# A weight split moved ahead of two layernorms, and memsets released earlier, in a six-part transformer block

## What was changed

The last step of `dve_output` also does its split, if there is a unit to split ahead. It does so in two of its calls: the one after the first cross-attention (unit 19) and the one after the second (unit 57). The causal stage, which did these two splits behind its layernorm, no longer does them. GpSimd's memsets in the causal stages and in the second cross-attention wait for the last add to x of the stage before (`s.x_added.at(before)`) instead of for the end of the layernorm.

```diff
         def dve_output(u0, per, ahead, upto, banks):
-
             for u in range(2 * per):
                 if u % per == per - 1:
                     dve.wait_ge(*s.unit_read.at(u0 + u + 1))
                     for t in range(TT):
                         dve_add_to_x(u // per, t, banks[TT * (u // per) + t])
-                if u0 + u + ahead < upto and u < 2 * per - 1:
+                if u0 + u + ahead < upto:
                     dve_split(u0 + u + ahead)
...
                 dve_layernorm(norm, [xn[:, t, :] for t in range(TT)])
-                dve_split(u_q + (3 if ahead == 4 else 1))
                 for i in range(KT // 2):
                     dve.wait_ge(*f.xnT_high_set.at(i + 1))
...
             def gpsimd_program():
                 wait_pool()
-                pool.wait_ge(*s.xn_set.at(norm))
+                pool.wait_ge(*s.x_added.at(before))
                 pool.memset(qz[:], 0.0).then_inc(*f.zeroed.up())
...
-                pool.wait_ge(*s.xn_set.at(4))
+                pool.wait_ge(*s.x_added.at(before))
                 pool.memset(ones[:], 1.0).then_inc(*f.ones_set.up())
                 for k in k_rows:
                     pool.wait_ge(*f.ones_set.now())
```

## The computation

```python
def _layernorm(x, axis=-1, eps=1e-05):
    m = jnp.mean(x, axis=axis, keepdims=True)
    v = jnp.var(x, axis=axis, keepdims=True)
    return (x - m) / jnp.sqrt(v + eps)

x = x + _L0_xattn_ref(_layernorm(x), ctx_4096, L0_xattn_Wq, L0_xattn_Wk, L0_xattn_Wv, L0_xattn_Wo)
x = x + _L0_attn_ref(_layernorm(x), L0_attn_w_q, L0_attn_w_k, L0_attn_w_v, L0_attn_w_out)
x = x + _L0_ffn_ref(_layernorm(x), L0_ffn_route_w, L0_ffn_A, L0_ffn_Bw)
x = x + _L1_xattn_ref(_layernorm(x), ctx_4096, ctx_4096, L1_xattn_Wq, L1_xattn_Wk, L1_xattn_Wv, L1_xattn_Wo)
x = x + _L1_attn_ref(_layernorm(x), L1_attn_Wq, L1_attn_Wk, L1_attn_Wv, L1_attn_Wo, L1_attn_cos, L1_attn_sin)
x = x + _L1_ffn_ref(_layernorm(x), L1_ffn_rmsnorm_weight, L1_ffn_Wg, L1_ffn_Wu, L1_ffn_Wd)
```

## Where the time went without the edit

| | |
|---|---|
| median of 3 runs | 2098.5 us (2097.11 to 2100.36) |
| profiled execution | 2098.5 us, span 2097.2 us |
| PE busy | 1925.6 us (92%) |
| PEld busy | 1414.5 us (67%) |
| DVE busy | 1277.0 us (61%) |
| ACT busy | 860.2 us (41%) |
| POOL busy | 547.3 us (26%) |
| mean granted TensorE clock | 0.962 |
| chain that ended last | PE 79%, DVE 11%, DMA 4%, ACT 3%, issue 3% |

### Profiler output for the unedited kernel

How to read it: one execution, slowest core, us unless ns; L and a number is a source line. 1 busy time by engine, 2 the same in 40 slices (tenths; PEclk the granted TensorE clock), 3 DMA queues, 4 the chain that set the end, 5 groups by cost and what they waited for, 6 DMA issues and landing times.

```text
span 2097.2 us, 29620 instructions
## 1 busy us (share of the span) xinstructions
PE 1925.6 (92%) x11932; PEld 1414.5 (67%) x11932; DVE 1277.0 (61%) x1590; ACT 860.2 (41%) x1409; POOL 547.3 (26%) x264
## 2 busy tenths in 40 slices
PE   7899999999997999999998997779999999988977
PEld 5799999999996778787777875423333333366833
DVE  3445445454444788888876754567777775266455
ACT  2211111111113556666564451036777777635411
POOL 0000000000001455465510000036777777510000
PEclk9999999999998999999999998879999999999989
DMA  5543433343226656666635426523333430045052
GB/s 175 172 121 93 124 98 115 97 124 94 83 76 165 206 191 196 190 204 218 216 96 150 163 72 160 126 81 79 86 91 72 92 72 1 21 147 214 1 193 70
DMA packets 154808, 259.30 MB, mean 124 GB/s; under 512 B 36477, under 2 KB 102321, under 8 KB 147505
## 3 DMA queue, kind: packets, MB, share of 16 engines
q1 hardware_dynamic: 154673, 257.42, 41.3%
HBM read 192.39 MB, written 61.76 MB: 121 GB/s over the span
## 4 chain that ended last, share of the span: by engine, by line
PE 79%; DVE 11%; DMA 4%; ACT 3%; issue 3%; SPq 0%; POOL 0%; ACTq 0%; DVEq 0%
PE psum L469 10%; PE psum L1701 7%; PE psum L1718 5%; PE psum L450 4%; PE psum L452 4%; PE psum L451 4%; DVE top L1890 4%; PE psum L437 3%; PE psum L278 3%; PE psum L279 3%; PE psum L280 3%; PE psum L1734 3%; PE psum L1682 3%; PE psum L810 3%; PE psum L417 2%
## 5 line engine op out<-in xcount | busy, mean ns | idle before, releaser
L1890 DVE TENSOR_REDUCE top<-psum 128x4 f32<-128x2048 f32 x128 | 293.1, 2290 | 116.0 <-PE psum L1682 115.8
L1960 POOL TENSOR_TENSOR added<-probs_f 128x1024 f32<-128x1024 f32 x126 | 299.1, 2376 | 182.0 <-ACT probs_f L1817 134.2
L1817 ACT ACTIVATE probs_f<-psum 128x512 f32<-128x512 f32 x512 | 278.5, 594 | 136.8 <-PE psum L1701 124.3
L602 DVE TENSOR_REDUCE top<-psum 128x2 f32<-128x512 f32 x272 | 186.5, 692 | 198.0 <-PE psum L437 198.0
L901 DVE TENSOR_TENSOR probs_low<-probs,probs_high 128x1024 fp32r<-128x1024 f32 x136 | 193.4, 1426 | 79.8 <-ACT probs L864 79.7
L863 ACT ACTIVATE probs_high<-psum 128x1024 fp32r<-128x1024 f32 x136 | 139.8, 1028 | 167.3 <-PE psum L812 155.7
L1701 PE MATMUL psum<-q_rows,k_rows 97*128 97x512 f32 x512 | 196.7, 459 | 0.7 <-ACT probs_f L1817 0.5
L1701 PEld LDWEIGHTS psum<-q_rows,k_rows 97*128 97x128 f32 x512 | 80.3, 190 | 170.1 <-ACT probs_f L1817 160.2
L450 PE MATMUL psum<-c_high,w_high 128*128 128x256 f32 (+1 forms) x672 | 190.6, 284 | 3.2 <-issue 3.2
L451 PE MATMUL psum<-c_low,w_high 128*128 128x256 f32 (+1 forms) x672 | 190.6, 284 | 0.0
L452 PE MATMUL psum<-c_high,w_low 128*128 128x256 f32 (+1 forms) x672 | 190.6, 284 | 0.0
(11 more groups left out here) (357 smaller groups left out, 3810.8 us busy)
## 6 DMA issues: line engine op xcount, KB each, us to landing
wf_rows<-in_ffn_w_dram SPq DMA_DIRECT2D x42, 512.0 KB, 4.3
staged<-in_ctxT_dram SPq DMA_DIRECT2D x32, 512.0 KB, 4.8
k_four<-k_high SPq DMA_DIRECT2D x128, 128.0 KB, 3.3
wf_rows<-in_ffn_w_dram SPq DMA_DIRECT2D x8, 1376.0 KB, 8.4
q_dram<-wf_turned SPq DMA_DIRECT2D x42, 256.0 KB, 2.3
gate_up<-q_dram SPq DMA_DIRECT2D x10, 1024.0 KB, 8.0
value_high<-v_high SPq DMA_DIRECT2D x32, 256.0 KB, 3.8
value_low<-v_low SPq DMA_DIRECT2D x32, 256.0 KB, 4.7
```

The source lines that it names most:

```text
L602: dve.tensor_reduce(top0[:, r0:r0 + 2, n], psum[:, bank, :].rearrange("p (i n) -> p i n", i=2), AX_X, ALU.max).then_inc(*b.bank_read.up())
L1817: act.activation(probs[:, n % 6, half * BANK:(half + 1) * BANK], psum[:, half, :], ACT.Exp, scale=scale).then_inc(*f.exped.up())
L1890: dve.tensor_reduce(top1[:, :, t, chunk], psum[:, MAXIMA:MAXIMA + G1, :], AX_X, ALU.max).then_inc(*f.max_read.up())
L1960: pool.tensor_tensor(added[pair % 4][:], probs[:, n % 6, :], probs[:, (n + 1) % 6, :], ALU.add).then_inc(*f.added.up())
```

## Timing with the edit

Slower: a run takes 0.53% more time than it did.

The changed kernel took 2109.57 us (median, 2103.76 to 2120.87), the kernel before 2099.12 us (2091.68 to 2107.41) over ten executions of each. The ratio is 1.0053, with a 95% interval of 1.003 to 1.0078: slower by some 11 us (6 to 16), where 2.3 us were forecast.

What follows compares the result with a forecast made beforehand. TensorE was taken to set the time, except between attention stages, where it waits for VectorE's layernorm chain. Two splits added there cost 2.3 us: 2098.5 + 2.3 = 2100.8 us, between 2098.0 and 2105.0.

Steps and rivals of the forecast that it cites:

- The splits, 1.15 us at each of two places: In the VectorE chain up to the layernorm's end, each moved split adds its issue interval, about 1.15 us: 2.3 us in all.
- Nothing is given back behind the transposes: Behind the layernorm, the moved splits save no time, since that path ran over ScalarE's copies; TensorE awaits no earlier panel loads.
- The memsets, a few tenths of a microsecond at most: GpSimd memsets, started 4 us earlier beside the layernorm, cost VectorE a few tenths of a microsecond at most for sharing.
- The way to slower, 2108.7 us: Normalising instructions wait for memset ends: 3.3 us second causal stage, up to 4.6 us second cross-attention; slower by over 0.2%: 0.22.

## Afterwards

### Why the prediction was wrong

**The main cause.** In these runs a TENSOR_SCALAR of VectorE that was issued while GpSimd wrote an uncut memset lasted at least until the memset had ended, even if it had only two elements per partition. The change let the memsets start at the last add to x, so that they covered the layernorm's small instructions, for which TensorE waits. The addition of eps took 1.52, 2.70 and 4.93 us at the three places instead of 0.17, and in the second cross-attention, with two memsets, the scaling by -0.5 took 2.70 us as well: (1.52 - 0.17) + 2 x (2.70 - 0.17) + (4.93 - 0.17) = 11.2 us. With 1.0 us for each of the two splits this is the 13.2 us by which the three gaps from the last add to the first transpose grew. With the memsets released early and the splits left where they were the kernel was slower by 13 us (ratio 1.0062, 1.0045 to 1.008); with the splits moved and the memsets left, by 3 us (1.0015, 1.0002 to 1.0027). Both together measured 11 us (1.0053, 1.003 to 1.0078). By the Trainium skill, page SBUF — State Buffer, section Who interferes with whom, VectorE and GpSimd share a pair of ports that whoever issues first keeps for its whole instruction, while the other is blocked. By the same section of the Trainium skill `tensor_scalar` is among the forms that can take the pair, when its operands meet the conditions for it. The holds of 1.35 to 4.76 us that end with the memset agree; that the ports are the cause is the page's account, not something that a run here isolates.

**The splits, 1.15 us at each of two places.** Right, if a little high. With the splits moved and the memsets left they lengthened the gap from the last add to the first transpose from 4.77 to 5.76 and 5.77 us. They do not add to what the released memsets cost by themselves: the memset ends at a fixed time after the add, so a split ahead of the held instruction only shortens its hold (it lasted 4.93 us with the split, 5.93 us without it, and the gap was 10.54 us both times).

**Nothing is given back behind the transposes.** For the splits this was borne out: with them alone the gaps grew by 2.0 us in sum, and the first matmul of the second weight unit came 1.3 and 0.8 us later after the add, 2.0 us in sum as well. The earlier panel loads bought nothing visible. For the whole change it was not quite so: of the 13.2 us of gap, 1.6 us came back in the two causal stages, where the first weight matmuls ran at a granted TensorE clock of 1.00 (0.39 us each) and before partly at 0.50 (up to 0.63 us each once they followed one another).

**The memsets, a few tenths of a microsecond at most.** This is the step that failed: the memsets cost 11.2 us of held TENSOR_SCALARs where nearly nothing was charged. It was drawn from one row: a split beside a memset took its usual 1.22 us. But the split is a TENSOR_TENSOR; the layernorm's chain has TENSOR_SCALARs, and no row of the kernel before showed one beside a memset. The two forms behave differently there: TENSOR_TENSOR, reciprocal and the statistics ran beside memsets in their usual time in every run, and the addition of eps, rewritten as TENSOR_TENSOR, took 0.16 us beside the memset while the next TENSOR_SCALAR lasted 3.85 us in its stead.

The trace of the kernel before did hold a warning that was overlooked: GpSimd can hold even the split. One of the 76 splits met a GpSimd TENSOR_TENSOR and took 2.56 us instead of 1.22:

```profile
1813.27 2.38 POOL L1960 TENSOR_TENSOR added<-probs_f 128x1024 f32<-128x1024 f32 x1
1814.17 2.56 DVE L265 TENSOR_TENSOR panel_fg0l<-panel,panel_fg0h 128x1024 fp32r<-128x1024 f32 x1 [31.17 <-ACT panel_fg0h L260]
```

A TENSOR_SCALAR with one element per partition, on the other hand, ended before the GpSimd TENSOR_SCALAR that had begun ahead of it:

```profile
695.00 1.04 POOL L1015 TENSOR_SCALAR wf_ints<-wf_rows 128x1024 bf16<-128x1024 f32 x1
...
695.77 0.15 DVE L926 TENSOR_SCALAR w_scale<-w_top 128x1 f32<-128x1 f32 x1
```

So whether VectorE is held depends on what both engines run, and one pair of forms says nothing of another.

**The way to slower, 2108.7 us.** The prediction named as its strongest rival that the large normalising instructions are held until the memset ends, at 3.3 us in the second causal stage and 4.6 us in the second cross-attention. The mechanism stood there, and its time lies 0.9 us from the measured median. That closeness is in part luck: with the splits it made 10.2 us of gap where 13.2 were found, of which 1.6 came back through the clock. Two of its parts were off. It held only the large instructions, so it charged nothing in the first causal stage; the small TENSOR_SCALARs are held too, and come sooner. There the cost was 2.35 us (gap 7.12 against 4.77), 1.35 of it the hold. And what stands behind the held instruction starts only when the memset has ended: in the second causal stage 2.86 us of square root, small instructions and normalising came after it (1866.06 to 1868.92), so the gap grew by 5.77 us where the rival had 1.15 + 3.3. Slower by over 0.2% was given a chance of 0.22, and the only evidence named against the hold was the split's row.

**How far the hold reaches.** Cut into pieces of 512 columns back to back, the memset of qz held the TENSOR_SCALAR as before (5.52 us, past eleven ends of pieces, which overlapped one another); with each piece waiting for the one ahead, the hold was 0.11 us and the gap 6.37 instead of 10.54 us. So a moment without a memset is enough to let VectorE go ahead. It is not always needed: overlapping one-partition pieces back to back did let it in, at the end of a piece, and the runs do not say why.

### What to carry to other kernels

Before work of GpSimd is moved under a stretch of VectorE work that somebody waits for, list the instructions of both engines by form. Beside a memset a TENSOR_TENSOR or a reciprocal was not held and a TENSOR_SCALAR was; beside a GpSimd TENSOR_TENSOR a VectorE TENSOR_TENSOR was held too. Work off the critical path is best put under VectorE work that the trace shows to run beside it in its usual time, or, as in the kernel before, behind the chain; if it has to overlap, cut it into pieces with a wait between them. And two changes that both delay a chain need not add up: measure each alone.

### What was not expected of the hardware

- A small instruction is held like a large one: a TENSOR_SCALAR of 128x2 elements, usually 0.17 us, lasted up to 5.93 us.
- A whole memset one partition wide (1x4096, 3.51 us) held VectorE to its end like one over all 128 partitions (128x4096, 3.52 us): the addition of eps lasted 2.70 us beside it, 2.53 more than alone.
- Back-to-back memsets of GpSimd overlap (0.514 us long, one each 0.47 us). Over all 128 partitions the hold went on past eleven of their ends, for 5.52 us; with pieces of one partition it ended with a piece.
- The hold works both ways: memset pieces of 0.52 us that began beside a running normalising instruction lasted 0.95 us.
